# The keys block of a two-layer transformer kernel: where contexts, bias rows, value maxima and query copies are handled

## The edit

The first two contexts are loaded into `heads` at the end of the experts block, and all four go by two buffers. The bias rows are split by VectorE in attention 0, pass through DRAM and are loaded as the two rows of `bias_parts`. The first product runs depth half by depth half: ScalarE makes the high part, VectorE the low part, TensorE first runs six matmuls whose results are not used. There are four turning banks where there were two. The value maximum is taken batch by batch. VectorE rounds the queries once, and ScalarE writes the three copies. The second half of the query integers is turned inside the attention block, among the first looks, through its score banks.

```diff
+                bias = sh.rows[0:1, ROWS["bq1"]:ROWS["bq1"] + 3 * D]
+                dve.tensor_copy(bias_hi[:, :], bias).then_inc(sh.bias_moved, 1)
+                dve.wait_ge(sh.bias_moved, 1)
+                dve.tensor_tensor(bias_lo[:, :], bias, bias_hi[:, :].bitcast(F32), ALU.subtract).then_inc(sh.bias_moved, 1)
...
+                if ctx_early:
+                    for b in range(2):
+                        sp.dma_start(sh.heads[:, b * NT // 2:(b + 1) * NT // 2, :].rearrange("p t d -> p (t d)").rearrange(
+                            "p (c n) -> p c n", c=C), dram["ctx"][b]).then_inc(ctx_early, 16)
+                    sp.wait_ge(ctx_early, 32)
...
+    BANKS = 4
...
+                sp.wait_ge(bias_moved, 34)
+                sp.dma_start(bias_parts[:, :].bitcast(F32), sh.bias_rows).then_inc(bias_moved, 16)
+                for b in range(2, BATCH):
+                    sp.wait_ge(ctx_split, b)
+                    sp.wait_ge(ctx_in, 16 * b)
+                    sp.dma_start(ctx_raw[b % 2], dram["ctx"][b]).then_inc(ctx_in, 16)
...
+                def project_first():
+                    pe.wait_ge(kv_read, 2)
+                    for c in range(C):
+                        pe.wait_ge(ctx_split, c + 1)
+                        hi, lo = weight(sh, "kv1", c)
+                        for kt in range(KT):
+                            rows = slice(kt * P, (kt + 1) * P)
+                            for n, (a, b) in enumerate(((ctx_hi, hi), (ctx_hi, lo), (ctx_lo, hi))):
+                                pe.matmul(kv[:, kt, :], a[:, c, rows], b, start=c == 0 and n == 0, stop=False,
+                                          skip_group_check=True)
+                            if c == C - 1:
+                                if kt == 0:
+                                    pe.wait_ge(ctx_hi_done, C + 1)
+                                    pe.wait_ge(bias_moved, 50)
+                                add_bias(kv[:, kt, :], D, 3 * D, start=False, stop=True).then_inc(kv_done, 1)
...
-                            last = pe.transpose(turn[n % 2][:, j * P:(j + 1) * P],
+                            last = pe.transpose(turn[n % BANKS][:, j * P:(j + 1) * P],
...
-                pe.wait_ge(bias_set, 4)
-                project(0)
+                warm_up(pe, xt_banks[3], sh.w_hi[1][:, 0:P], sh.w_hi[1][:, 0:2 * D], 6)
+                project_first()
...
+                act.wait_ge(ctx_in, 16)
+                for c in range(C):
+                    act.activation(ctx_hi[:, c, :], ctx_raw[0][:, c, :], ACT.Copy).then_inc(ctx_hi_done, 1)
...
+                for half in range(2):
+                    act.wait_ge(q_rounded, half + 1)
+                    act.activation(q_ints[:, half * TH // 2:(half + 1) * TH // 2, 0:3, :],
+                                   rounded[half].unsqueeze(2).to_broadcast([P, TH // 2, 3, HD]), ACT.Copy).then_inc(staged, 1)
+                    if half == 0:
+                        for n in range(QTURNS // 2):
+                            act.wait_ge(turned, TURNS + n + 2)
+                            act.activation(sh.q_stack[:, 8 * n:8 * n + 8, :],
+                                           turn[n % BANKS][:, :].rearrange("p (h k) -> p h k", h=8),
+                                           ACT.Copy).then_inc(stacked, 1)
...
+                for c in range(C):
+                    dve.wait_ge(ctx_hi_done, c + 1)
+                    dve.tensor_tensor(ctx_lo[:, c, :], ctx_raw[0][:, c, :], ctx_hi[:, c, :].bitcast(F32),
+                                      ALU.subtract).then_inc(ctx_split, 1)
...
+                    most = sh.v_inverse[:, :] if isinstance(b, int) else most_now
+                    key_step(dve.tensor_reduce(most, own.rearrange("p k j -> p j k"), AX.X, ALU.max,
+                                               apply_absolute_value=True))
+                    key_step(dve.tensor_tensor(sh.v_inverse[:, :], sh.v_inverse[:, :], most, ALU.max))
...
-                dve.tensor_reduce(sh.v_inverse[:, :], values[:, :, :].rearrange("p k j -> p j k"), AX.X, ALU.max,
-                                  apply_absolute_value=True).then_inc(v_most_ready, 1)
+                dve.sem_inc(v_most_ready, 1)
...
-                    step.each(dve.tensor_scalar(q_ints[:, own, part, :], now, MAGIC, -MAGIC, ALU.add, ALU.add)
-                              for part in range(3))
-                    dve.sem_inc(staged, 1)
...
+                round_queries(0)
+                scale_queries(0)
+                round_queries(1)
+                dve.wait_ge(turned, TURNS + 1)
+                split_queries(0)
+                dve.wait_ge(staged, 1)
+                scale_queries(1)
...
+                split_queries(1)
...
+        TURNS_AT = (2, 4, 6, 8)
...
+                def turn_second_half(i):
+                    pe.wait_ge(stacked, stacked_last - len(TURNS_AT) + i + 1 - SCORES)
+                    for j in range(8):
+                        pair = 8 * (len(TURNS_AT) + i) + j
+                        last = pe.transpose(query_bank[i % SCORES][:, j * P:(j + 1) * P],
+                                            q_ints[:, 2 * pair:2 * pair + 2, :, :].rearrange("p h a d -> p (h a d)"),
+                                            sh.ident_bf[:, :])
+                    last.then_inc(turned, 1)
...
                     look_scores(n, (1, 0))
+                    if n in TURNS_AT:
+                        turn_second_half(TURNS_AT.index(n))
...
                     act.activation(own, own, ACT.Identity, bias=v_shift[:, 1:2]).then_inc(v_ready, 1)
+                    n = len(TURNS_AT) + i
+                    act.wait_ge(turned, key_turns + n + 2)
+                    act.activation(sh.q_stack[:, 8 * n:8 * n + 8, :],
+                                   query_bank[i % SCORES].rearrange("p (h k) -> p h k", h=8),
+                                   ACT.Copy).then_inc(stacked, 1)
```

More of the change, by code:

```diff
@@ L558, in _ @@
                 to_slots(1, 1, None)
+                sp.wait_ge(sh.bias_moved, 2)
+                for i, part in enumerate((bias_hi, bias_lo)):
+                    sp.dma_start(sh.bias_rows[i:i + 1, :], part[:, :].bitcast(F32)).then_inc(sh.bias_moved, 16)
                 with sp.Fori(0, BATCH - 2) as b:
@@ L1368, in keys_queries1_block @@
         ctx_hi, ctx_lo = sb("ctx_hi", [P, C, KEYS], F32R), sb("ctx_lo", [P, C, KEYS], F32R)
+        ctx_raw = [sh.heads[:, b * NT // 2:(b + 1) * NT // 2, :].rearrange("p t d -> p (t d)").rearrange(
+            "p (c n) -> p c n", c=C) for b in range(2)]
         room = sh.q_stack[:, :, :].rearrange("p a n -> p (a n)").bitcast(F32).rearrange("p (i n) -> p i n", i=4)
-        ctx_raw = room[:, 0, :].rearrange("p (c n) -> p c n", c=C)
         keys, scaled, parts = (room[:, i, :].rearrange("p (h d) -> p h d", d=HD) for i in range(1, 4))
@@ L1375, in keys_queries1_block @@
         ones, bias_parts = sb("ones", [2, P], F32R), sb("bias_parts", [2, 3 * D], F32R)
-        bias = sh.rows[0:2, ROWS["bq1"]:ROWS["bq1"] + 3 * D]
-        queries = sh.heads[:, :, :].rearrange("p t (h d) -> p (t h) d", h=H)
+        most_now = sh.rows[:, 0:D]
+        heads_halves = [sh.heads[:, i * NT // 2:(i + 1) * NT // 2, :].rearrange("p t (h d) -> p (t h) d", h=H)
+                        for i in range(2)]
+        rounded = heads_halves
+        queries = sh.rows[:, 0:4 * D].rearrange("p (i d) -> p i d", d=HD), heads_halves[0]
         q_inverse = sb("q_inverse", [P, TH])
@@ L1380, in keys_queries1_block @@
         stats, aggr = sb("stats", [P, NT, 6]), sb("aggr", [P, NT, 2])
-        rstd, xn, minus_mean = sb("rstd", [P, NT]), sh.heads, sb("minus_mean", [P, NT])
+        rstd, xn, minus_mean = sb("rstd", [P, NT]), sh.values[:, NK - NT:NK, :], sb("minus_mean", [P, NT])
         kv = ctx.enter_context(nc.psum_tensor("kv", [P, KT, 2 * D], F32))
-        turn = [ctx.enter_context(nc.psum_tensor(f"turn{i}_k1", [P, 8 * P], BF16)) for i in range(2)]
-        xt_banks = [ctx.enter_context(nc.psum_tensor(f"xt_bank{n}_k1", [P, 512], F32)) for n in range(2)]
-        xt_banks += [tile[:, :].bitcast(F32) for tile in turn]
+        turn = [ctx.enter_context(nc.psum_tensor(f"turn{i}_k1", [P, 8 * P], BF16)) for i in range(BANKS)]
+        xt_banks = [tile[:, :].bitcast(F32) for tile in turn]
         kv_keys = kv[:, :, 0:D].rearrange("p k (h d) -> p k h d", d=HD)
         q_bank = kv[:, :, :].rearrange("p k (h d) -> p (k h) d", d=HD)
-        ctx_in, ctx_hi_done, ctx_split = sem("ctx_in_k1"), sem("ctx_hi_k1"), sem("ctx_split_k1")
+        ctx_in, ctx_hi_done, ctx_split = sh.ctx_in, sem("ctx_hi_k1"), sem("ctx_split_k1")
         kv_done, kv_read, dve_step = sem("kv_done"), sem("kv_read"), sem("dve_step_k1")
@@ L1393, in keys_queries1_block @@
         stage_done, turned, stacked = sem("stage_done_k1"), sem("turned_k1"), sem("stacked_k1")
[L1394 to L1397, removed]
+        inverse_ready, parts_set, bias_moved, mean_ready = (
+            sem("inverse_ready"), sem("parts_set"), sh.bias_moved, sh.mean_ready)
```

(63 more changed lines are left out.)

28 lines of the change are left out of this document (11 added, 17 removed).

## What the kernel has to compute

```python
def _fq_sym(x, axis):
    s = jnp.max(jnp.abs(x), axis=axis, keepdims=True) / 127.0
    s = jnp.maximum(s, 1e-08)
    q = jnp.clip(jnp.round(x / s), -127.0, 127.0) * s
    return x + jax.lax.stop_gradient(q - x)
...
q = (x @ Wq + bq).reshape(1, B * N, H, hd)          # B*N = 1024 rows, H*hd = 16*16
kv = (cond @ Wkv + bkv).reshape(1, -1, 2, H, hd)     # 4 batches of 512 keys
k, v = (kv[:, :, 0], kv[:, :, 1])
...
q = _fq_sym(q, axis=-1)
k = _fq_sym(k, axis=-1)
v = _fq_sym(v, axis=2)                               # over all 2048 keys
attn = jnp.einsum('bhqd,bhkd->bhqk', q, k)
attn = jax.nn.softmax(attn.astype(jnp.float32), axis=-1)
attn = _fq_unsigned(attn, axis=-1)
out = jnp.einsum('bhqk,bhkd->bhqd', attn, v)
```

## The kernel as it stood

| what | us |
|---|---|
| median of 3 runs | 1137.62 (1135.16 to 1144.23) |
| the profiled execution's own time | 1139.63 |
| span of the profiled execution | 1137.9 |
| busy in the span: TensorE matmul | 977.0 (86%) |
| busy in the span: VectorE | 798.4 (70%) |
| busy in the span: ScalarE | 717.2 (63%) |
| busy in the span: GpSimd | 553.9 (49%) |

### Its profile

How to read it: one execution, slowest core, us unless ns; L and a number is a source line. 1 busy time by engine, 2 the same in 40 slices (tenths; PEclk the granted TensorE clock), 3 DMA queues, 4 the chain that set the end, 5 groups by cost and what they waited for, 6 DMA issues and landing times. The chain is left out here.

```text
span 1137.9 us, 23740 instructions
## 1 busy us (share of the span) xinstructions
PE 977.0 (86%) x8334; PEld 630.1 (55%) x8334; DVE 798.4 (70%) x1239; ACT 717.2 (63%) x1187; POOL 553.9 (49%) x611
## 2 busy tenths in 40 slices
PE   3799966999999997687369999999999998788994
PEld 3355444789999986566213333333333335468993
DVE  5222147578888868588989988898889833647875
ACT  3477644147777741376449888888888885416860
POOL 5466764500000032442458887788878887150005
PEclk9899987999999999789559999999999998889997
DMA  5766550457777731100000000000000001055983
GB/s 197 199 183 182 127 199 37 144 153 220 227 220 229 231 109 39 48 19 1 1 1 2 1 2 1 3 1 2 2 1 2 2 1 57 5 193 157 263 261 111
DMA packets 78046, 108.97 MB, mean 96 GB/s; under 512 B 8976, under 2 KB 50064, under 8 KB 77584
## 3 DMA queue, kind: packets, MB, share of 16 engines
q1 hardware_dynamic: 74320, 99.53, 29.2%
q0 software_dynamic: 3072, 8.39, 2.3%
q10 hardware_dynamic: 576, 0.01, 0.0%
HBM read 83.26 MB, written 24.64 MB: 95 GB/s over the span
## 5 line engine op out<-in xcount | busy, mean ns | idle before, releaser
L1906 ACT ACTIVATE exps<-score,k_scale 128x512 f32<-128x512 f32 x512 | 313.9, 688 | 35.4 <-PE score L1749 30.4
L1921 DVE TENSOR_REDUCE most_a<-look 128x2 f32<-128x1024 f32 x256 | 304.6, 1222 | 37.5 <-PE look L1712 29.9
L1878 POOL TENSOR_SCALAR rounded_a<-exps 128x1024 f16<-128x1024 f32 x172 | 180.1, 1047 | 47.3 <-ACT exps L1906 37.5
L1749 PE MATMUL score<-q_now_a,ki_stack 64*128 64x512 bf16 x512 | 159.3, 385 | 5.5 <-ACT exps L1906 5.5
L1712 PE MATMUL look<-k_stack,q_stack 64*128 64x512 bf16 x512 | 147.2, 403 | 14.0 <-DVE most_a L1921 9.5
L1761 PE MATMUL out<-exps,sum_col_a 128*32 128x256 f32 x2048 | 157.6, 387 | 0.6 <-ACT exps L1906 0.6
L1073 POOL DMA_INDIRECT xn_f<-expert_rows_out,place_f x16 | 15.9, 996 | 288.4 <-DMA expert_rows_out<-rows_out_f 284.2
L1253 DVE TENSOR_TENSOR weights_lo_f<-weights_raw_f,weights_hi_f 128x768 fp32r<-128x768 f32 x113 | 108.2, 958 | 0.1
L611 POOL TENSOR_SCALAR probs<-probs,exp_max_now,exp_min 128x1024 f32<-128x1024 f32 x64 | 79.0, 1243 | 39.0 <-ACT probs L768 38.7
L1878 POOL TENSOR_SCALAR rows<-exps 128x1024 f16<-128x1024 f32 x84 | 88.0, 1047 | 20.3 <-ACT exps L1906 15.7
L1749 PEld LDWEIGHTS score<-q_now_a,ki_stack 64*128 64x128 bf16 x512 | 38.1, 94 | 104.0 <-ACT exps L1906 69.9
(11 more groups left out here) (336 smaller groups left out, 2383.0 us busy)
## 6 DMA issues: line engine op xcount, KB each, us to landing
weights_raw_f<-in_gu_f SPq DMA_DIRECT2D x125, 256.0 KB, 2.8
weights_raw_f<-in_d_f SPq DMA_DIRECT2D x125, 128.0 KB, 3.2
rows_in_f<-expert_rows_in SPq DMA_DIRECT2D x34, 256.0 KB, 3.3
keys<-flat_k_halves SPq DMA_DIRECT2D x32, 256.0 KB, 4.8
expert_rows_out<-rows_out_f SPq DMA_DIRECT2D x32, 256.0 KB, 3.2
expert_rows_in<-rows_out_f SPq DMA_DIRECT2D x1, 4608.0 KB, 15.7
flat_k_halves<-flat_k SPq DMA_DIRECT2D x16, 256.0 KB, 2.6
queries<-flat_q_halves SPq DMA_DIRECT2D x64, 64.0 KB, 2.5
```

The lines of the kernel that those rows point to most:

```text
L1749: pe.matmul(score[n % SCORES][:, :], sh.ki_stack[rows, group % PAIRS, c * P:(c + 1) * P], q_now[group % 2][rows, :], start=True, stop=True ...
L1878: pool.tensor_scalar(rounded[step % ROUNDED][:, :, :], exps[step % EXPS][:, :, :], 1.0, -SHIFT if step // 2 % 2 else SHIFT, ALU.mult, ALU. ...
L1906: act.activation(exps[step % EXPS][:, h, :], score[(2 * step + h) % SCORES][:, :], ACT.Exp, scale=sh.k_scale[:, c, 2 * (group % PAIRS) + h ...
L1921: dve.tensor_reduce(most[n // UNITS % 2][:, n % UNITS // KT, :, n % KT], look[bank_of["look", n]][:, :, :], AX.X, ALU.max).then_inc(look_r ...
```

## On the chip

The kernel needs nearly the same time, 0.37% less.

The changed kernel takes 1133.61 us (median of 18 runs, 1131.61 to 1137.22) against 1137.53 us for the kernel before on the same chips (18 runs): a ratio of 0.9963, with a 95% interval of 0.9953 to 0.9974. That is 3.9 us less, where 10.1 us were forecast.

A forecast was written before the change was run, and what follows sets the result against it. VectorE was taken to set the keys block's end, before which attention cannot start. Start -7.6, key loop -1.5, queries -4.0 and +3.0 given back sum to -10.1 us: 1127.5 us, range 1123.5 to 1132.5.

The forecast's parts named there:

- the sum of the key loop: Keys block, loop over four batches: VectorE stays the limit and the loop gets 1.5 us shorter.
- The value maximum by batches: Keys block: the 7.30 us maximum becomes a quarter (1.83 us) and small maximum (about 0.35 us) per batch, 8.7 us.
- The waits for projected keys: Keys block: VectorE's waits, 2.09 us shown for batch 2, go because four banks let TensorE finish its transposes earlier.
- The start: Keys block's beginning: early contexts, split on two engines and warmed TensorE bring batch 0's second maximum 7.6 us earlier.
- The queries: Keys block's end: two times 1.90 us of integer copies go to ScalarE and small waits fill, about 4 us less.
- The time given back at the attention's start: Attention block: ScalarE's query copies between value conversions make GpSimd's sums, then the first shift, 3 us later.
- The other side: Slower end: four key maxima cost 7.30 us each, transposes stall VectorE; adds 21.9 us, about 1149 us; slower by over 1%: 0.04.

## Looking back

### Why the prediction was wrong

It forecast 1127.5 us, from 1123.5 to 1132.5; 1133.61 us was measured. The direction was right. The step that failed is the sum of the key loop, the stretch from the second key maximum of batch 0 to the first reduction of the queries: forecast as 1.5 us shorter, measured as 1.74 us longer. That is 3.2 of the 5.9 us missing between the forecast 10.1 and the 4.2 us that the traces show.

- **The main cause: VectorE stood still beside GpSimd, for which the sum had no term.** The change put GpSimd's clearing of the integer values' spare columns, 3.52 us, from a moment when VectorE was idle to one when it rounds batch 0's keys, and the rounding took 3.25 instead of 0.69 us. With the clearing moved to the block's start and nothing else changed, the rounding took 0.69 us and the key loop was 2.38 us shorter; with ScalarE clearing the same memory at the old moment, 0.69 us and 2.30 us. The timed ratios of these two runs (0.9950 and 0.9938, against 0.9963) point the same way, but their intervals overlap with it; the traces decide. The Trainium skill, SBUF — State Buffer, section "SBUF: two separate sides", says that VectorE and GpSimd share a pair of ports under an exclusive lock that the first to start keeps for its whole instruction; on VectorE's side it names operations in a two-port mode, or with two inputs in SBUF against a GpSimd operation that reads SBUF. The traces agree as far as they go: the rounding ended 0.53 us after the clearing did, and a copy from PSUM beside the same clearing took its usual 1.22 us. Which mode an operation runs in, no trace shows. The sign was there before the change: in the trace of the kernel before, a scale operation that took 0.19 to 0.49 us in the other batches took 1.12 us and ended 0.04 us after GpSimd's subtraction.
- **The value maximum by batches was priced too low.** Forecast at 8.7 us against 7.3 us for one maximum, the four parts and their maxima took 10.6 us. Of the 1.9 us between 8.7 and 10.6, 1.1 us is GpSimd again: the first maximum took 1.52 instead of 0.42 us beside a subtraction. With one maximum after the loop VectorE reached the queries 3.94 us earlier, counted from VectorE's first addition of `y_f` in the experts block, and no wait for projected keys came back.
- **The waits for projected keys** went, as forecast, and were worth more than the 2.9 us that the sum implies: in the kernel before, 0.93 and 2.09 us in batch 2 and 1.47 us in batch 3, of which 0.53 us stays in the changed kernel: 0.4 + 2.1 + 1.5 = 4.0 us. With two turning banks in the changed kernel the loop was 1.37 us longer.
- **The start** gained 6.43 us, forecast 7.6. The difference lies within what TensorE's clock does there: in the changed kernel's trace the six unused matmuls run at a granted clock of 0.50 and take 2.9 us; in two traces of variants with the same six they ran at 1.00, took 1.6 us, and the gain at the start was 8.0 us. Removing the six gives little, as the product then runs its own first 3.6 us at 0.55: it ends 0.2 us sooner. Loading the contexts late costs 2.2 us of the gain.
- **The queries** gained 2.79 us, forecast 4.0. The copies of the integers were priced rightly: back on VectorE they lengthen the stretch by 3.89 us. What is missing, 1.2 us, stands at the stretch's end, where a negation of the query scales, 0.23 us before, took 1.43 us beside GpSimd's clearing of `q_stage` and ended 0.08 us after it. Freed of that, VectorE meets another limit: in three variants the negation took 0.30 us, but VectorE then waited 0.7 us for the value scale, and the stretch was only 0.51 us shorter. The prediction had nothing for either.
- **The time given back at the attention's start** was rightly seen and sized: 2.51 us, forecast 3.0. With ScalarE's query copies set behind its value conversions it was gone, and the kernel's ratio went from 0.9963 to 0.9932. The 0.75 us more that the trace shows behind the first exponential are within what that piece varies by from trace to trace (14.40 to 15.63 us in the variants).

The other side, as the forecast had it (each of four parts costing the whole 7.30 us, and the transposes among the looks stalling VectorE), did not come: a part takes 1.92 to 1.99 us, and the first 16 looks take 18.29 us, 18.19 us before. Open remains how much of the changed kernel's remaining loop is lost beside GpSimd: where that was mended in one place, part of it came up in another (with the clearing moved, the maximum of batch 1 took 1.21 instead of 0.42 us).

### What to carry to other kernels

When VectorE sets the pace, look at what GpSimd runs beside it: an operation moved to a moment when its own engine is idle can hold VectorE for most of its length (here 2.56 of 3.52 us), and the profile shows this as a long busy time of the victim, not as a wait. Compare its end with the end of GpSimd's operation. Before splitting a reduction to fill waits, check that another part of the same change does not remove them; here the parts cost 3.9 us of the loop once the waits were gone (whether they would pay with the waits there, no run tested). Work moved into a later block is not free because its engine was idle: it may stand ahead of what the next chain waits for.

### What the runs showed of the hardware

- The price of standing beside GpSimd depends on the form of VectorE's operation. Elementwise with one input in SBUF, the rounding took 3.25 instead of 0.69 us beside a clearing, and scale operations 1.46 and 1.80 instead of 0.20 us beside a subtraction. With two inputs in SBUF, a maximum beside the subtraction took 2.57 instead of 0.42 us, where it began 0.05 us after GpSimd and ended 0.28 us after it. A copy from PSUM beside the clearing took 1.22 us, as always, and a strided reduction from SBUF beside another clearing of 1.80 us took 1.95 us, no more than the 1.92 to 1.99 us of the others.
- Letting ScalarE write the same memory at the same moment cost VectorE nothing: the rounding took 0.69 us in the middle of ScalarE's 3.64 us.
- A strided maximum over four values per output took 1.9 to 2.0 us for 1024 numbers, over sixteen 7.2 to 7.3 us for 4096; a reduction of 1024 numbers from PSUM took 1.22 us.
- After the same 2.5 us of idling TensorE's granted clock was 0.50 or 0.51 in twelve of the fourteen traces with unused matmuls and 1.00 in two; with six of them the first product ended 1.6 us earlier at 1.00.
